# Newton steps of one layer norm on GpSimd, earlier middle parts, a later w2 wait and later up copies in a two-layer transformer kernel

## The edit

Four things change. The norm of the combined tiles: VectorE still makes variance, first guess and negated mean, and GpSimd then takes the three Newton steps and the shift, thirteen small operations; on VectorE the rest of query piece (1,1) comes ahead of the first maximum. Two middle parts of that preparation go ahead of one copy of values on ScalarE. In the experts TensorE waits for the split w2 behind the second tile's w1 product, at the first w2 product, and no longer ahead of it. In the FFN ScalarE's copies of the up pairs begin two pieces later (at the fourth turn of the loop), three pairs are measured in PSUM and no longer two, the up maxima are spread otherwise over the loop, and the last of them stands behind the reduction that feeds the first of the two scales.

```diff
--- before.py
+++ after.py
@@ -240,6 +240,8 @@
         tg_bias = sem("tg_bias")
         value_bias = sem("value_bias")
         back_shift = sem("back_shift")
+        back_guess = sem("back_guess")
+        back_step = sem("back_step")
         gate_int = sem("gate_int")
         o_high = sem("o_high")
         o_low = sem("o_low")
@@ -481,7 +483,19 @@
         assert QC % 2 == 0 and PIECES == BANKS // 2 and PIECES % UP_PAIRS == 0
         W0_AT = 2 * TB + 2
         W0_TURNS = [W0_AT, W0_AT + 1, W0_AT + 3]
-        PAIRS_SOON = 2
+        PAIRS_SOON = 3
+        COPY_AT = 3
+
+        def maxima_at(i):
+
+            if i == 0:
+                return range(2)
+            if i == 2:
+                return range(2, 3)
+            if COPY_AT + PAIRS_SOON <= i < PIECES - 1:
+                return range(i - COPY_AT, i - COPY_AT + 1)
+            return {PIECES - 1: range(PIECES - 4, PIECES - 2), PIECES: range(PIECES - 2, PIECES - 1)}.get(i, ())
+
         X_HIGH_DVE = 2
 
         GATE_PARTS = PIECES + 1
@@ -840,6 +854,23 @@
                                           in_offset=bass.IndirectOffsetOnAxis(ap=pos_i[:, k, i:i + 1], axis=0),
                                           ).then_inc(gathered[i], 16)
 
+            def back_root():
+
+                cols = norm_cols("back")
+                a, half = nw1[:, cols], nw2[:, cols]
+                gp.wait_ge(back_guess, 3)
+                for k in range(3):
+                    root = rstd[:, cols] if k else guess[:, cols].bitcast(F32)
+                    gp.tensor_tensor(a, root, root, ALU.mult).then_inc(back_step, 1)
+                    gp.wait_ge(back_step, 4 * k + 1)
+                    gp.tensor_tensor(a, a, half, ALU.mult).then_inc(back_step, 1)
+                    gp.wait_ge(back_step, 4 * k + 2)
+                    gp.tensor_scalar(a, a, 1.5, 1.0, ALU.add, ALU.mult).then_inc(back_step, 1)
+                    gp.wait_ge(back_step, 4 * k + 3)
+                    gp.tensor_tensor(rstd[:, cols], a, root, ALU.mult).then_inc(back_step, 1)
+                    gp.wait_ge(back_step, 4 * k + 4)
+                gp.tensor_tensor(shift[:, cols], shift[:, cols], rstd[:, cols], ALU.mult).then_inc(back_shift, 1)
+
             def low_part(layer, kind, p, c):
 
                 gp.wait_ge(mid_done, made(layer, kind, p, c) + 1)
@@ -878,6 +909,7 @@
                 low_part(1, "k", 2, 0)
                 low_part(1, "k", 2, 1)
                 low_part(1, "q", 1, 0)
+                back_root()
                 low_part(1, "q", 1, 1)
                 low_part(1, "k", 3, 0)
                 split_max(B, 0)
@@ -1198,9 +1230,9 @@
                 high_part(1, "k", 2, 1)
                 take_half(1, 1, 1)
                 high_part(1, "q", 1, 0)
-                take_half(1, 2, 0)
                 middle_part(1, "k", 2, 1)
                 middle_part(1, "q", 1, 0)
+                take_half(1, 2, 0)
                 high_part(1, "q", 1, 1)
                 write_back(0)
                 high_part(1, "k", 3, 0)
@@ -1413,8 +1445,8 @@
                 if i == 1:
                     sigmoid(0)
                     sigmoid(1)
-                if 1 <= i <= UP_KEPT:
-                    copy_pair(i - 1)
+                if COPY_AT <= i < COPY_AT + UP_KEPT:
+                    copy_pair(i - COPY_AT)
                 if i > 1:
                     sigmoid(i)
 
@@ -1585,9 +1617,15 @@
 
             def back_root():
 
-                root_norm("back")
-                dve.scalar_tensor_tensor(shift[:, 0:ROUTED], mv[:, 0:ROUTED, 0], -1.0, rstd[:, 0:ROUTED],
-                                         ALU.mult, ALU.mult).then_inc(back_shift, 1)
+                cols = norm_cols("back")
+                for i in NORM_TILES["back"]:
+                    last = dve.bn_aggr(mv[:, i, :], stats[:, i, :])
+                link(dve, last)
+                link(dve, dve.tensor_scalar(ve[:, cols], mv[:, cols, 1], EPS, None, ALU.add))
+                link(dve, dve.tensor_scalar(guess[:, cols], ve[:, cols].bitcast(I32), 1, None, ALU.arith_shift_right))
+                dve.tensor_scalar(nw2[:, cols], ve[:, cols], -0.5, None, ALU.mult).then_inc(back_guess, 1)
+                dve.tensor_scalar(guess[:, cols], guess[:, cols], -1.0, ROOT_BITS, ALU.mult, ALU.add).then_inc(back_guess, 1)
+                dve.tensor_scalar(shift[:, cols], mv[:, cols, 0], -1.0, None, ALU.mult).then_inc(back_guess, 1)
 
             def add_value_bias():
 
@@ -1681,9 +1719,8 @@
                 back_stats(7)
                 back_root()
                 add_value_bias()
-                maxima(B, 0, range(1))
                 rest_of(1, "q", 1, 1)
-                maxima(B, 0, range(1, 4))
+                maxima(B, 0, range(4))
                 rest_of(1, "k", 3, 0)
                 maxima(B, 0, range(4, 14))
                 rest_of(1, "k", 3, 1)
@@ -1998,16 +2035,17 @@
                                                     ALU.mult, ALU.max, cmx[:, 32 + i:33 + i])
                 return last.then_inc(prod_done, 1)
 
-            for j in range(PAIRS_SOON):
-                pair_max(j).then_inc(up_maxed, 1)
             for i in range(PIECES + 1):
+                for j in maxima_at(i):
+                    last = pair_max(j)
+                    if j < PAIRS_SOON:
+                        last.then_inc(up_maxed, 1)
                 dve.wait_ge(sig_done, i + 1)
                 dve.tensor_scalar(steps_piece(i), sig_piece(i), SIG_STEPS, None, ALU.mult).then_inc(sig_round, 1)
-                if i > PAIRS_SOON:
-                    pair_max(i - 1)
                 product(i)
             dve.wait_ge(prod_done, PIECES + 1)
             dve.tensor_reduce(cm[:, 0:1], cmx[:, 32:33 + PIECES], AX.X, ALU.max).then_inc(col_max, 1)
+            link(dve, pair_max(PIECES - 1))
             dve.tensor_reduce(cm[:, 1:2], cmx[:, 0:PIECES], AX.X, ALU.max).then_inc(col_max, 1)
             spread_max(2, 7)
             next_scale(0, sc[:, S_G:S_G + 1], S_2, F_2).then_inc(scales, 1)
@@ -2517,6 +2555,9 @@
                     hidden(m, q, 1)
                 if t is None or t + 2 < SLOT_TILES:
                     turn_slots(m, q, 2)
+                if t == 0:
+                    pe.wait_ge(w2_early, EARLY_EXPERTS * FC * D // 512)
+                    pe.wait_ge(w2_low, len(W2_LATE))
                 pe.wait_ge(h_high, 2 * n + 2)
                 wait(pe, ys_ready, n - 1)
                 for r in range(2):
@@ -2536,8 +2577,6 @@
             turn_slots(0, 1, 0)
             pe.wait_ge(x_upd, NT)
             hidden(0, 0, 0)
-            pe.wait_ge(w2_early, EARLY_EXPERTS * FC * D // 512)
-            pe.wait_ge(w2_low, len(W2_LATE))
             expert_tile(0, 0, 0)
             expert_tile(0, 1, 1)
             with pe.Fori(1, (SLOT_TILES - 3) // 2) as m:
```

## The computation

```python
x = x + tanh(g_xattn[0]) * attention0(layernorm(x), ctx)          # 4 x 512 tokens, width 256, 16 heads
x = x + tanh(g_ffn[0])   * experts(layernorm(x))                  # 8 experts, top 2, on the first 1024 tokens' slots
x = x + tanh(g_xattn[1]) * attention1(layernorm(x), ctx)          # with biases
x = x + tanh(g_ffn[1])   * quantised_ffn(layernorm(x))            # 768 hidden columns

def layernorm(x):                       # mean and variance over the row
    return (x - mean) / sqrt(var + 1e-5)

def experts(xs):                        # per tile of slots: h = gelu(xs @ w1), ys = h @ w2
    h = gelu(ragged_dot(xs, w1, tokens_per_expert))
    ys = ragged_dot(h, w2, tokens_per_expert) * weight
    ...

def quantised_ffn(x):
    x = act_qdq(x)                      # act_qdq: scale = max|x| / 32767, over the whole tensor
    up = act_qdq(x @ w_up.T)
    gate = act_qdq(x @ w_gate.T)
    sig = fixed_qdq_u16(sigmoid(gate))
    gate = act_qdq(gate * sig)
    o = act_qdq(gate * up)
    return o @ w_down.T
```

## The kernel as it stood

| what | value |
|---|---|
| median of 3 runs | 872.63 us (872.58 to 874.93) |
| the profiled execution's own time | 875.18 us |
| its span in the trace | 873.2 us |
| mean granted TensorE clock | 0.967 of full speed |
| TensorE matmul busy | 806.9 us (92%) |
| VectorE busy | 639.4 us (73%) |
| ScalarE busy | 554.3 us (63%) |
| GpSimd busy | 216.6 us (25%) |
| chain that ended last, by engine | PE 77%, DVE 10%, ACT 7%, issue 3%, DMA 2% |

### Profiler output for the unedited kernel

How to read it: one execution, slowest core, us unless ns; L and a number is a source line. 1 busy time by engine, 2 the same in 40 slices (tenths; PEclk the granted TensorE clock), 3 DMA queues, 4 the chain that set the end, 5 groups by cost and what they waited for, 6 DMA issues and landing times.

```text
span 873.2 us, 15450 instructions
## 1 busy us (share of the span) xinstructions
PE 806.9 (92%) x4898; PEld 483.9 (55%) x4899; DVE 639.4 (73%) x1222; ACT 554.3 (63%) x743; POOL 216.6 (25%) x344
## 2 busy tenths in 40 slices
PE   9999999999997999999898999999999969992198
PEld 6543333333356999999864433333333557881198
DVE  5898888888777232225268978888888388988975
ACT  4557777777765444444245667777777677496985
POOL 3342111573052331001071523000003608100000
PEclk9999999999999999999999999999999989996599
DMA  8898476663025555654389653443320000000002
GB/s 292 178 272 252 98 181 171 148 172 99 2 95 176 193 182 185 215 200 181 126 265 263 196 179 76 87 88 80 75 62 2 0 1 1 1 1 0 0 25 73
DMA packets 67569, 106.90 MB, mean 122 GB/s; under 512 B 24374, under 2 KB 46774, under 8 KB 67510
## 3 DMA queue, kind: packets, MB, share of 16 engines
q1 hardware_dynamic: 55580, 65.73, 29.0%
q0 software_dynamic: 10208, 37.75, 13.0%
q10 hardware_dynamic: 1728, 2.75, 0.9%
HBM read 78.37 MB, written 27.44 MB: 121 GB/s over the span
## 4 chain that ended last, share of the span: by engine, by line
PE 77%; DVE 10%; ACT 7%; issue 3%; DMA 2%; SPq 1%; POOL 0%; DVEq 0%; ACTq 0%; POOLq 0%
PE PS L2361 14%; PE PS L2329 13%; PE PS L2350 12%; PE PS L2508 9%; PE PS L2524 5%; PE PS L2461 3%; PE PS L2529 3%; PE PS L2602 2%; PE PS L2275 2%; PE PS L2292 2%; PE PS L2312 2%; PE PS L2375 2%; PE PS L2630 1%; PE PS L2635 1%; PE PS L2639 1%
## 5 line engine op out<-in xcount | busy, mean ns | idle before, releaser
L1708 DVE TENSOR_REDUCE MX<-PS 128x1 f32<-128x512 f32 x512 | 320.9, 682 | 44.2 <-PE PS L2329 43.6
L1258 ACT ACTIVATE Pt<-PS 128x1024 f32<-128x1024 f32 x256 | 248.1, 1021 | 100.9 <-PE PS L2350 100.9
L2329 PE MATMUL PS<-KSt,BIG 96*128 96x512 bf16 x512 | 175.8, 384 | 3.5 <-DVE bias_row L1595 2.7
L2350 PE MATMUL PS<-BIG,KSt 99*128 99x512 bf16 x512 | 150.1, 379 | 2.0 <-ACT Pt L1258 1.4
L2361 PE MATMUL PS<-Pt,VS 128*17 128x512 f32 x1024 | 137.1, 601 | 0.0
L2329 PEld LDWEIGHTS PS<-KSt,BIG 96*128 96x128 bf16 x512 | 40.4, 97 | 144.4 <-DVE MX L1708 88.0
L2508 PE MATMUL PS<-KSt,Pt 128*128 128x128 f32 x736 | 87.7, 278 | 2.3 <-issue 2.3
L2508 PEld LDWEIGHTS PS<-KSt,Pt 128*128 128x128 f32 x736 | 85.8, 195 | 2.7 <-issue 2.7
L2350 PEld LDWEIGHTS PS<-BIG,KSt 99*128 99x128 bf16 x512 | 49.5, 98 | 56.0 <-ACT Pt L1258 4.8
L1820 DVE COPY KSt<-PS 128x256 f32<-128x256 f32 x23 | 9.7, 424 | 94.2 <-PE PS L2492 94.2
L896 POOL TENSOR_TENSOR MP<-MX,zrow 128x16 bf16<-128x16 f32 x32 | 7.0, 220 | 250.0 <-DVE MX L1708 250.0
(11 more groups left out here) (221 smaller groups left out, 1324.7 us busy)
## 6 DMA issues: line engine op xcount, KB each, us to landing
Pt<-in_w POOLq DMA_DIRECT2D x21, 1024.0 KB, 5.3
qk_parts<-BIG SPq DMA_DIRECT2D x64, 192.0 KB, 3.3
W<-in_w POOLq DMA_DIRECT2D x8, 1024.0 KB, 6.7
BIG<-qk_parts SPq DMA_DIRECT2D x32, 192.0 KB, 3.3
KSt<-qk_parts SPq DMA_DIRECT2D x32, 192.0 KB, 3.8
v_rows<-BIG SPq DMA_DIRECT2D x8, 544.0 KB, 4.3
VS<-v_rows SPq DMA_DIRECT2D x32, 136.0 KB, 3.5
BIG<-qk_parts SPq DMA_DIRECT2D x32, 128.0 KB, 3.9
```

The lines of the kernel that those rows point to most:

```text
L1258: act.activation(PP[:, 2 * (kc % 2) + half, :, :].rearrange("p h t -> p (h t)"), ST[half], ACT.Exp, scale=DK ** -0.5).then_inc(exp_done, 1)
L1708: dve.tensor_reduce(MX[:, g % 2, i % TB, i // TB:i // TB + 1], ring(i), AX.X, ALU.max, negate=True).then_inc(max_taken, 1)
L2329: pe.matmul(ring(i), QS[0:ROWS, g, h, qc * P:(qc + 1) * P], KS[0:ROWS, g, h, :], start=True, stop=True).then_inc(max_done, 1)
L2350: last = pe.matmul(ST[half][:, i * S:(i + 1) * S], KS[0:ROWS + PARTS, g, h, kc * P:(kc + 1) * P], QS[0:ROWS + PARTS, g, h, :], start=True, ...
```

## Forecast, written ahead of the run

Three places one behind the other on the path to the end were taken to add: 1.1 + 0.9 + 1.8 + 1.0 = 4.8 us, 4.4 kept for friction, giving 868.2 us, between 865.8 and 871.2.

## On the chip

About level: a run takes 0.21% less time than it did.

The kernel after the change took 872.32 us (median of 20 runs, 869.22 to 875.23). The kernel before, run beside it, took 874.47 us (median of 20 runs, 872.23 to 876.03); the 872.63 us that stood ahead was the median of its first three runs. The ratio is 0.9979, 95% interval 0.9970 to 0.9988: faster by 1.8 us, with 1.0 to 2.6 us as the interval (the two medians lie 2.15 us apart). The span of the profiled execution fell from 873.2 to 870.1 us.

The account below looks back on a forecast made before the run.

Parts of the forecast that it names:

- the term for the preparation of attention 1: Preparation of attention 1: VectorE is freed some 3.3 us earlier, of which 1.8 us remain as gain.
- Experts, forecast 2.0 us: Experts, around the second w1 product: 1.1 us from the wait that goes, 0.9 us from the clock staying up.
- The 1.1 us: Experts: TensorE's time between the end of the w2 wait and the second w1 product, forecast to begin at about 278.2.
- The clock: Experts, second w1 product: a shorter gap may keep the clock up, for up to 1.8 us; half, 0.9, was counted.
- Three sub-steps: Preparation: VectorE free some 3.3 us earlier; thirteen GpSimd operations take 3.9 us; the rest of the high part holds VectorE's maxima.
- The step that failed: Preparation: ScalarE writes four tiles in 2.07 us, makes the next high part by 474.4; VectorE's rest follows at 474.45, before 476.31.
- FFN, forecast 1.0 us: FFN: VectorE's early idle is partly filled, and ScalarE starts the next stage at 800.6 in place of 801.58.
- the end of the last product: FFN: the last product was to end 1.4 us earlier.
- What the last maximum gives back: FFN: the last maximum hides the spreading of the scale but keeps VectorE from using it at once; 0.4 us.
- TensorE's stall: FFN, fourth up pair: TensorE stalls 2.7 us, with slack behind it.
- The forecast's strongest way to a slower kernel: FFN up product: the stall lowers TensorE's clock, pairs take over 5 us, GpSimd chain gives nothing; about 877 us, slower 0.06.

## Review

### Why the prediction was wrong

It forecast 4.4 us less; 1.8 us (1.0 to 2.6) were measured. Its direction came true, and so did the mechanism in two of its three stages; the term for the preparation of attention 1 had the wrong sign.

**The main cause.** The gain comes from the later w2 wait, and what the norm part was to add isn't there. With only the w2 wait moved the kernel took 871.37 us against 874.58 (ratio 0.9963, interval 0.9949 to 0.9978), with only the norm part 875.17 (1.0011, interval 1.0000 to 1.0023), with only the up copies and maxima 873.66 (0.9992, interval 0.9980 to 1.0004). By these ratios that is -3.2, +1.0 and -0.7 us, in sum -2.9. Each part is uncertain by more than 1 us, so the sum agrees with the measured -1.8.

**Experts, forecast 2.0 us, 3.2 us measured with this part alone.** The step that TensorE waits for VectorE's last split of w2 ahead of the second w1 product was right. Its size was not. The 1.1 us between the end of this wait and the product, in which by the kernel's code the engine fetches a register's value, were taken as staying; after the change both products run as one, 64 matmuls in 7.38 us, so that the whole gap of 2.1 us goes. The clock was worth 1.6 us where it fell (5.4 us for the product and not 3.8); it was counted at half of 1.8, as a chance. In three traces with the gap it fell in two: one and the same product took 5.43, 5.38 and 3.81 us behind 2.1 us of idle time. The Trainium skill, on the page "TensorE: Matmul & The Clock Gate", section "Part 1: The HAM clock gate", says of the slow matmuls at a kernel's start that their number varies from run to run. These traces agree, for a gap in the middle of a kernel.

**Preparation of attention 1, forecast 1.8 us of gain, measured 0 to 2 us of loss.** Three sub-steps held: VectorE gets free earlier, so that the first row maximum starts 2.5 us earlier against the bias product (a TensorE product some 20 us ahead of it, here the mark from which times in this stage are counted); GpSimd's thirteen small operations take 3.6 us (3.9 forecast); VectorE then stands behind the rest of keys (3,0), a subtraction that needs the high part of this piece. The step that failed is that ScalarE would make the high part of keys (3,0) as soon as it had written four tiles. It doesn't, before or after: it waits some 1.5 us for the store of keys (2,0), which frees the buffer, and the change doesn't touch that store. The wait is 1.49 us in the trace of before and 1.55 us in that of after, each ended by a DMA. This high part comes 25.63 us behind the bias product before the change and 25.67 after it. So VectorE's rest of keys (3,0), forecast 1.9 us earlier, came 0.7 us earlier (26.4 us behind the bias product, before 27.1).

Nor did the stage keep those 0.7 us. VectorE's freed time turned into a wait of 3.02 us, TensorE waited 2.90 us, and from the bias product to the first score product it took 48.57 us and 48.65 us in two kernels with the norm part, against 47.64 to 48.28 us in four without it. TensorE came back from its wait at a granted clock of 0.57. That looks like the reason, but the clock had fallen as far in this stage before the change, 6 us earlier and behind a wait of 2.70 us; of the four kernels without the norm part it fell there in two (48.04 and 48.28 us) and not in the other two (47.64 and 48.02 us). How much the place of the slow stretch costs stays open.

Two runs on top of the change bear on this. With the store issued 1.8 us earlier the high part started 1.7 us earlier, at 24.0 us and without a wait; VectorE waited 1.70 us and TensorE 1.57 us, the clock stayed at 1.00, the stage fell to 46.1 us and the kernel to 869.99 us (ratio 0.9950 to before). So it is the store that holds the high part. With VectorE's order changed instead, so that it had five more maxima to do ahead of the rest of keys (3,0), TensorE still waited 2.54 us, came back at 0.50, and the stage took 49.05 us: more work for VectorE doesn't fill this hole. The kernel took 870.01 us with it (ratio 0.9957), as little as with the earlier store; where that time was gained isn't known, and of the 2.3 us by which its trace is shorter than that of the changed kernel 1.3 lie ahead of the edit. The Trainium skill, page "DMA: Bandwidth & Descriptors", section "Queues, rings and completion order", says that each DMA engine takes the descriptors of a ring in the ring's order. The run with the earlier store agrees, as the high part started 1.7 us earlier with four loads and one store fewer ahead of its store; but the store was also issued earlier by as much, so the run doesn't test the order by itself.

**FFN, forecast 1.0 us, measured 0.7.** From the reduction of the gate's maxima to ScalarE's first scaled piece it takes 42.47 us instead of 43.16, and 42.46 with this part alone. The mechanism was right; the mis-sized term is the end of the last product, forecast 1.4 us earlier and measured 1.0 us earlier (39.9 us behind that reduction, before 41.0). What the last maximum gives back between this product and ScalarE's start was 0.35 us, and 0.4 was forecast. TensorE's stall, forecast at 2.7 us, was 2.57 us, and the pair behind it was slow. The forecast's strongest way to a slower kernel was that this stall would keep the clock down for the rest of the up product. It didn't happen here: the granted clock was 0.59 in the 4 us with the slow pair and 0.98 in the next 4 us, and the slack took it up.

**The absolute time.** 868.2 us was forecast from 872.63, the median of three runs, and 872.32 was measured. Of the 4.1 us between, 1.8 are the base, which stood at 874.47 over twenty runs, and 2.3 the gain (4.4 forecast, 2.15 between the two medians of twenty).

### What to carry to other kernels

Ahead of counting an engine's freed time as a gain, look up what releases the next instruction that it waits for; a wait of 1.5 us on a DMA that the change leaves alone holds all that is hung on it, and here most of the freed time came out as idle time of the same engine. Compare the granted clock of a whole stage before and after, and not only behind the new wait: here it was 0.57 over some 4 us in both, at another place. A wait that is moved behind work of the same engine can save more than the wait itself, where other work between the wait and the next matmul was exposed by it (2.1 us and not 1.1).

### What the runs showed of the hardware

- The same idle time of 2.1 us on TensorE was followed by the lower clock in two traces (granted clock 0.58 and 0.52 over the next 2 us, the product 5.43 and 5.38 us) and not in a third (1.00, 3.81 us). An idle time of 2.7 us in the preparation of attention 1 was followed by it in two traces (0.57 over 4 us in both) and not in two others (1.00). A part of the scatter of the kernel before can come from this; it was seen in traces, not counted over the timed runs.
- Small GpSimd operations in a chain, 128x8 with a semaphore between each, follow one another at 0.28 us, with 0.20 us shown as busy.
- Two of VectorE's small operations on 128x8 in this norm took 1.1 us each before the change, while GpSimd's operations on 128x512 ran beside them, and the others 0.17 us; after the change, with no such GpSimd operation beside them, all of them took 0.17 us. Whether the GpSimd operations are the cause was not tested.
